# A long convolution in a four-layer kernel: the last inverse transform placed behind all the transposes of the folded sums

### What is the reference?

```python
up = einsum('bld,de->ble', u, in_w) + in_b            # 256 -> 768 channels
uc = short convolution of up with 3 taps, per channel
x0, x1, v = uc[:, :D], uc[:, D:2*D], uc[:, 2*D:]
vx = v * x1
y  = irfft(rfft(vx, 2*L) * rfft(k, 2*L))[..., :L]     # k: the long filter
yv = ((y + vx * filt_bias) * x0).transpose(0, 2, 1)
out = einsum('bld,de->ble', yv, out_w) + out_b
```

### Which lines change?

In the step's list of TensorE the third and fourth transposes of batch i+1 now stand ahead of the last inverse piece of batch i; in ScalarE's list their evictions stand ahead of the eviction of that piece. Before the loop, TensorE waits for all but the last piece of the filter's spectrum to be read out before it writes the first forward piece into banks that the filter used.

```diff
 # scalar, body
             do(1, first_tap(5))
             do(1, keep_vt((0, 1)))
+            do(1, keep_vt((2, 3)))
             do(0, keep_anti)
-            do(1, keep_vt((2, 3)))
             do(2, take(0))
             do(2, take(1))
 # tensor, body
             do(1, project(5))
             do(1, turn_vx((0, 1)))
+            do(1, turn_vx((2, 3)))
             do(0, inverse(3))
-            do(1, turn_vx((2, 3)))
             do(2, turn(0))
             do(1, forward(0))
             do(2, turn(1))
 # tensor, before the loop
         turn(0)(0, 1)
+        pe.wait_ge(lf["done"], lf["count"] - 1)
         forward(0)(0, 0)
         turn(1)(0, 1)
```

### What did one profiled run look like?

One profiled execution on the slowest core, in us unless ns is written; L12 is line 12 of the kernel. 1 busy time (PEld: TensorE's weight loads), 2 busy tenths in 40 slices (PEclk: granted clock), 3 DMA queues, 4 the chain that ended last, 5 costly groups with the idle time before them and its releaser, 6 DMA issues.

```text
span 2923.5 us, 43096 instructions
## 1 busy us (share of the span) xinstructions
PE 2753.1 (94%) x16116; PEld 2121.5 (73%) x16116; DVE 1717.1 (59%) x3382; ACT 1431.5 (49%) x2352; POOL 677.1 (23%) x677
## 2 busy tenths in 40 slices
PE   5799999869979999989999999999999999999997
PEld 2365565547757878878878787878787877778897
DVE  6698899747746676654535354534444353556665
ACT  3444434236634444336655455554555455545553
POOL 0244345437731221110101010110101010211112
PEclk8999999989989999999999999999999999999999
DMA  2245665545640110120101032321333133577641
GB/s 89 45 86 114 119 136 104 102 101 133 157 108 31 43 43 29 36 107 10 44 15 44 15 115 102 134 103 58 130 138 137 44 123 130 183 242 267 199 111 58
DMA packets 176299, 291.36 MB, mean 100 GB/s; under 512 B 13107, under 2 KB 136965, under 8 KB 166928
## 3 DMA queue, kind: packets, MB, share of 16 engines
q1 hardware_dynamic: 150160, 238.95, 24.8%
q0 software_dynamic: 25984, 50.34, 9.7%
HBM read 188.59 MB, written 67.11 MB: 87 GB/s over the span
## 4 chain that ended last, share of the span: by engine, by line
PE 75%; DMA 7%; DVE 6%; POOL 4%; issue 3%; ACT 3%; SPq 1%; POOLq 0%; DVEq 0%; ACTq 0%
PE t_pg L98 8%; PE t_pg L100 8%; PE t_pg L99 8%; PE t_pH L98 4%; PE t_pH L100 4%; PE t_pH L99 4%; PE t_pH L1236 4%; PE t_pH L1238 4%; PE t_pH L1237 4%; DMA hy_pm<-hy_pm 4%; PE la_pA L98 2%; POOL hy_yf L2366 2%; PE la_pA L100 2%; PE t_pT L1944 2%; PE la_pA L99 2%
## 5 line engine op out<-in xcount | busy, mean ns | idle before, releaser
L1213 DVE TENSOR_TENSOR t_gp_lo<-t_gp_lo_whole,t_gp_hi 128x512 fp32r<-128x512 f32 x512 | 415.6, 814 | 713.1 <-ACT t_gp_hi L1208 711.0
L1203 ACT ACTIVATE t_gp_lo_whole<-t_pg,t_b 128x512 f32<-128x512 f32 x384 | 261.9, 682 | 411.2 <-PE t_pg L100 406.1
L98 PE MATMUL t_pg<-t_hp_hi,t_w_lo 128*128 128x512 f32 x1024 | 407.6, 398 | 0.0
L100 PE MATMUL t_pg<-t_hp_hi,t_w_hi 128*128 128x512 f32 x1024 | 404.1, 395 | 0.0
L99 PE MATMUL t_pg<-t_hp_lo,t_w_hi 128*128 128x512 f32 x1024 | 404.0, 395 | 0.0
L1208 ACT ACTIVATE t_gp_hi<-t_gp_lo_whole 128x512 fp32r<-128x512 f32 x512 | 323.7, 632 | 16.3
L1236 PE MATMUL t_pH<-t_w_hi,t_gp_lo 128*128 128x256 f32 x1024 | 289.9, 283 | 0.0
L1238 PE MATMUL t_pH<-t_w_hi,t_gp_hi 128*128 128x256 f32 x1024 | 287.0, 280 | 0.0
L1237 PE MATMUL t_pH<-t_w_lo,t_gp_hi 128*128 128x256 f32 x1024 | 286.7, 280 | 0.0
L98 PEld LDWEIGHTS t_pg<-t_hp_hi,t_w_lo 128*128 128x128 f32 x1024 | 193.5, 189 | 47.9 <-ACT t_gp_lo_whole L1203 10.1
L100 PEld LDWEIGHTS t_pg<-t_hp_hi,t_w_hi 128*128 128x128 f32 x1024 | 193.6, 189 | 44.8
(11 more groups left out here) (255 smaller groups left out, 5331.5 us busy)
## 6 DMA issues: line engine op xcount, KB each, us to landing
t_tw<-expert_rows_dram SPq DMA_DIRECT2D x64, 1024.0 KB, 7.2
hy_pm<-hy_pm POOLq DMA_DIRECT2D x64, 512.0 KB, 4.8
t_xres<-x_after SPq DMA_DIRECT2D x32, 512.0 KB, 5.5
t_base<-base_rows_dram SPq DMA_DIRECT2D x64, 256.0 KB, 7.8
batch_weights<-t_mw SPq DMA_DIRECT2D x64, 256.0 KB, 2.3
t_raw<-batch_weights SPq DMA_DIRECT2D x128, 128.0 KB, 6.6
hy_x<-u_dram SPq DMA_DIRECT2D x16, 512.0 KB, 5.7
hy_zy<-u_dram POOLq DMA_DIRECT2D x8, 1024.0 KB, 9.6
```

Source lines behind the costliest of these rows:

```text
L98: pe.matmul(out, w_lo, x_hi, start=start, stop=False)
L100: return pe.matmul(out, w_hi, x_hi, start=False, stop=stop)
L1203: act.activation(self.g[s], self.pg[s][:, :], ACT.Gelu_apprx_tanh, bias=bias).then_inc(self.g_done, 1)
L1213: dve.tensor_tensor(self.gp[s][1][:, :], self.g[s], self.gp[s][0][:, :].bitcast(F32), ALU.subtract).then_inc(self.lo_done, 1)
```

### How long did it take before?

| what | before |
|---|---|
| time, median of 3 runs | 2923.74 us (2921.78 to 2933.01) |
| profiled execution: its own time, and its span | 2925.44 us, 2923.5 us |
| PE busy | 2753.1 us (94%) |
| VectorE busy | 1717.1 us (59%) |
| ScalarE busy | 1431.5 us (49%) |
| GpSimd busy | 677.1 us (23%) |
| share of PE in the chain that ended last | 75% |
| mean granted clock of TensorE | 0.974 |

### What was predicted before the run?

The prediction took no single engine to bound the end of a step. It added 10 us for the later projections and some 3 us for the lower clock to the time before, and stated 2935 us, range 2922 to 2946.

### What happened to the run time?

New time over old: 1.0078, so slower.

| what | before | after |
|---|---|---|
| time, median of all runs of the comparison | 2925.22 us (4 runs) | 2949.68 us (4 runs) |
| ratio | | 1.0078, 95% interval 1.0056 to 1.0100 |
| span of the profiled execution | 2923.5 us | 2944.4 us |
| mean granted clock of TensorE | 0.974 | 0.969 |

A forecast was written before the change was run, and what follows sets the result against it.

The forecast's parts named there:

- no single engine bounds the end of a step: End of a convolution step: GpSimd releases the last inverse at 416.87 us while ScalarE is still behind; no engine alone bounds.
- the inverse would start 3.8 to 3.9 us late: Last inverse of a step: it waits for transposes held by ScalarE's evictions, 3.8 to 3.9 us, or 1.8 us in two steps.
- TensorE saves 2.4 us behind the inverse: Behind the inverse: 1.04 us of transposes and 1.36 us of waiting go, but the projection still needs VectorE, some 9.2 us.
- The order's price: Convolution steps: five start the output projection about 2 us late, two come out even, the last is untouched; +10 us.
- which was to stay untouched: The last convolution step was counted as untouched by the change, adding nothing to the +10 us.
- the clock's term: TensorE around the inverse: idle grows from about 1.1 to near 3.8 us; half the steps at lower clock add some 3 us.
- the added wait hides: Ahead of the loop: the added wait should not show, since the first forward piece is ready long before its products begin.
- little absorbs the loss: Later convolution steps follow the delayed one, so little of the loss is absorbed; no size of its own.
- The way to the other side: Delayed chain has slack against VectorE's next step; TensorE's saved 2.4 us come through in half the steps: 2915 us.

### Why the kernel became slower, and why the prediction fell short

The main cause is a queue on ScalarE. In the changed order the last inverse piece of a step stands behind the third and fourth transposes; these reuse two PSUM banks and wait until ScalarE has evicted the first two transposes; and those evictions stand in ScalarE's list behind the first tap of the last short convolution, for which ScalarE idles 2.8 us until VectorE lets it start. Before, TensorE did the inverse in that gap: in the fifth step it started 0.05 us after GpSimd had released it, and 4.66 us after the change. With the evictions moved ahead of the tap, and nothing else changed, the same order took 2917.6 us instead of 2949.7, less than the 2927.5 of the kernel before that ran beside it; the same move in the old order changed nothing (ratio 1.0001).

The loss has two parts of nearly the same size. The wait itself is about 12 us: with three matmuls that nothing reads put into TensorE's idle time of each step, so that its granted clock was 1.00 over the transposes and the inverse of the first seven steps, the changed kernel took 2937.1 us, ratio 1.0041. The lower clock is the other 11 us, the difference to 1.0078; the intervals of the two ratios leave it between about 3 and 19 us, and the 9.9 us by which TensorE's busy time grew, with as many matmuls as before, speak for the middle of that.

The prediction, point by point:

- That GpSimd releases the inverse while ScalarE is still behind, that the inverse would then start late, and that no single engine bounds the end of a step: right. Seven of the eight steps showed the wait for the evictions, 20.1 us in all.
- That the inverse would start 3.8 to 3.9 us late in most steps and 1.8 us in two: right in mechanism. With the three filling matmuls it was 3.88 us in the third, fifth and sixth steps; in the changed kernel it was 4.64 to 4.66 us in four steps, because the two transposes themselves ran slower (1.80 to 1.97 us at a granted clock of 0.50 to 0.54, instead of 1.04 us at 1.00), and 2.57 and 1.67 us in the two steps where the evictions begin together with the release.
- That TensorE saves 2.4 us behind the inverse but the projection then waits for VectorE's gating, 9.2 us behind the inverse's start: right. With an inverse of 3.62 us, at a granted clock of 1.00, it was 9.17 us (424.66 to 433.83 us in the kernel with three filling matmuls), with a wait of 0.37 us for VectorE.
- The order's price, +10 us from five steps at 2 us each: right in size; 11.2 us by the medians with the clock held. It was made up a little otherwise. Four steps lost 1.8 to 1.9 us each from the release to the projection, and two came out even, as foreseen (11.26 and 11.28 us, as in a step of the kernel before with an inverse of 3.72 us). The seventh, in which the inverse had stood 6.75 us behind the release already, lost 3.3 us with the fill in it and 2.3 us without. The eighth, which was to stay untouched, lost 1.0 to 1.2 us, with an inverse of 6.3 to 6.5 us at a mean granted clock of 0.56 to 0.59 instead of 5.3 us at 0.70; why its clock was lower is open.
- The failed step is the clock's term. The prediction took "half of the steps" at the lower clock for "some 3 us"; the runs showed 11 us. That a lower clock lengthened the inverse of 5.41 us, the trace of the kernel before does show: 0.68 over it, against 1.00 over the one of 3.72 us. That a longer idle stretch would bring more of it was the author's estimate; ahead of these two inverses the idle time was 1.22 and 1.06 us, nearly the same. What bears it out came after: 3.90 us of idle time and then 0.50 over the transposes, against 1.00 with 2.7 us of matmuls put in. No row or run gives the 3 us: four steps at 1.69 us (5.41 less 3.72) are 6.8 us. Two things were missed beside that. Six of the seven steps with the wait, not half, had an inverse of 4.21 to 5.34 us, at a mean granted clock of 0.86 to 0.67, instead of 3.62 us at 1.00. And the idle stretch stood ahead of the transposes too: in five steps they took 0.8 to 0.9 us more, at 0.50 to 0.54.
- That the added wait hides: right as far as the runs can tell (ratio 1.0002 with the wait alone). That little absorbs the loss: right; the eighth step was 20.4 us late, and the spans differ by 20.9 us.
- The way to the other side, that the saved 2.4 us come through because the chain has slack: it has none. With the clock held the projection followed the inverse by 9.1 to 9.2 us instead of 11.2, so some 2 us a step were saved behind the inverse, but the inverse itself came 3.9 us late and nothing absorbed that. A gain, of 9 us, came only with the evictions moved ahead.

The 2949.7 us measured lie 3.7 us above the range that was given and 14.7 us above the forecast. Some 8 us of that are the clock's term. Another 1.7 us were lost in adding up: 2923.7, 10 and 3 make 2936.7, not 2935. The kernel before was 1.5 us slower in the comparison than the time that the forecast started from, and the order's price was 1 to 2 us above its term; the rest is within the spread of the runs. That the forecast lies near the 2937 us of the changed kernel with the clock held is in part luck, since it contains 3 us for a clock that did not fall there. About 1 us of the loss may be the start-up, which had drifted by 0.8 us ahead of any changed instruction; over the traces of all the kernels the release of the first step lies between 161.7 and 163.6 us, so this is of the size of their spread.

### What carries over to other kernels?

When an instruction is put behind others in an engine's list, look at what the others wait for, and then at what stands ahead of that in the other engine's list: here a tap that was waiting for a third engine sat ahead of two 0.6 us evictions, and moving the tap behind them turned a loss of 0.8% into a gain of 0.3%. The idle stretch made on TensorE was paid for twice here: once as waiting, 12 us, and once as slower matmuls in the pieces right behind it, transposes included, 11 us. So look for both. To split the two, fill the idle time with matmuls that nothing reads, and size the fill by the records of the trace: here one f32 call of 512 columns was two records of about 0.44 us, and six calls, longer than the gap, hid the effect that three showed.

### What did the runs show of the hardware?

- TensorE's granted clock was 0.69 and 0.80 over two stretches with a 3.90 us idle time and the transposes behind it, and 1.00 where 2.7 us of matmuls stood in the same place and 1.33 us of idle time were left. Eight records of the transposes took 1.97 us at a granted clock of 0.50 against 1.04 to 1.14 us at 1.00, and the inverse of sixteen records 5.34 us at a mean of 0.67 against 3.62 to 3.72 us at 1.00.
- The drop was not the same from step to step: behind the same 3.90 us wait the inverse took 4.99 us in one step, at a mean of 0.72, and 4.21 us in another, at 0.86. Behind a wait of 1.84 us in the fourth step the transposes took 1.17 us and the inverse 5.30 us, at 0.68; in the kernel with TensorE's part of the change alone the wait there was 1.85 us and the inverse took 3.62 us, at 1.00. In the kernel before, the second step had an inverse of 5.41 us, at a mean of 0.68, behind an idle time of 1.22 us, and of 3.72 us, at 1.00 and behind 0.33 us, in a kernel that differs only by the wait ahead of the loop.
